# A four-stage model block: in every other channel block GpSimd adds the halves of the last group of weighed scan states, and several tasks of the schedule move

**Profiler page.** The page is one execution under the profiler, slowest core; times in us unless marked ns, Lnnn a source line. Parts: engine busy times, 40 slices in busy tenths (PEclk is TensorE's granted clock), DMA queues, the critical chain, the costliest instruction groups (busy, mean ns, idle before and its releaser), DMA issues.

```text
span 1770.4 us, 21566 instructions
## 1 busy us (share of the span) xinstructions
PE 1651.6 (93%) x6226; PEld 1102.7 (62%) x6226; DVE 1463.1 (83%) x2154; ACT 999.7 (56%) x2122; POOL 896.1 (51%) x683
## 2 busy tenths in 40 slices
PE   8999999999998889999999999999999999888796
PEld 3445444444545578777777777777777777566442
DVE  4778878778886489999899899899899898998245
ACT  3234333433353378788677777786786786775200
POOL 1111111111132267877777677777777777785111
PEclk9999999999999899999999999999999999999889
DMA  8000000100010130300300301202102102300101
GB/s 323 24 13 26 29 19 18 36 19 18 12 38 16 62 111 1 120 1 1 132 1 14 119 1 42 90 0 91 43 1 96 36 1 96 103 1 12 31 30 66
DMA packets 38933, 83.87 MB, mean 47 GB/s; under 512 B 8288, under 2 KB 9568, under 8 KB 38816
## 3 DMA queue, kind: packets, MB, share of 16 engines
q1 hardware_dynamic: 38816, 82.51, 13.8%
HBM read 70.70 MB, written 11.80 MB: 47 GB/s over the span
## 4 chain that ended last, share of the span: by engine, by line
PE 44%; issue 20%; DVE 19%; POOL 13%; ACT 3%; DMA 1%; DVEq 0%; POOLq 0%; SPq 0%; ACTq 0%
PE a_mm L779 12%; DVE c_decay L1544 9%; POOL c_state L1334 9%; PE c_y L1615 8%; PE a_down_bank L822 7%; PE c_front L1647 6%; PE c_front L1662 2%; PE c_back L1714 2%; DVE a_work L434 2%; PE d_out L2158 1%; POOL c_z L1369 1%; POOL c_dtx L1357 1%; POOL c_dt L1355 1%; DVE a_act L500 1%; PE c_back L1662 1%
## 5 line engine op out<-in xcount | busy, mean ns | idle before, releaser
L1334 POOL TENSOR_TENSOR c_state<-c_dtx,c_B_all 128x1024 f32<-128x1024 f32 x256 | 599.4, 2356 | 92.3 <-PE c_y L1615 83.1
L1544 DVE TENSOR_TENSOR_SCAN c_decay<-c_decay,c_state 128x1024 f32<-128x1024 f32 x256 | 586.3, 2290 | 27.7 <-POOL c_state L1334 11.3
L1615 PE MATMUL c_y<-c_state,c_ident 128*128 128x256 f32 x2048 | 492.1, 384 | 23.4 <-DVE c_state L1546 20.6
L1405 ACT ACTIVATE c_decay<-c_dt,c_A_neg 128x256 f32<-128x256 f32 x1024 | 426.0, 463 | 146.4 <-DVE c_state L1546 131.2
L1615 PEld LDWEIGHTS c_y<-c_state,c_ident 128*128 128x128 f32 x2048 | 385.9, 191 | 103.2 <-DVE c_state L1546 31.0
L1546 DVE TENSOR_TENSOR c_state<-c_decay,c_C_all 128x1024 f32<-128x1024 f32 x256 | 313.4, 1224 | 8.8
L1647 PE MATMUL c_front<-c_xnT,c_in_proj 128*128 128x256 f32 x992 | 239.2, 388 | 12.1 <-ACT c_xc L1467 12.1
L1647 PEld LDWEIGHTS c_front<-c_xnT,c_in_proj 128*128 128x128 f32 x992 | 185.4, 192 | 55.8 <-ACT c_xc L1467 16.9
L822 PE MATMUL a_down_bank<-a_w_down,a_actT 128*128 128x512 f32 x352 | 163.7, 615 | 4.1 <-ACT a_actT L709 4.1
L320 POOL TENSOR_TENSOR a_rstd<-a_var_eps,a_minus_half 128x3 f32<-128x3 f32 x22 | 18.8, 854 | 272.7 <-DVEq L548 223.2
L779 PE MATMUL a_mm<-a_w_gate,a_xnT 128*128 128x512 f32 (+1 forms) x384 | 153.4, 556 | 2.0 <-ACT a_xnT L655 2.0
(11 more groups left out here) (265 smaller groups left out, 1854.8 us busy)
## 6 DMA issues: line engine op xcount, KB each, us to landing
c_B_all<-bc_rows SPq DMA_DIRECT2D x32, 512.0 KB, 7.2
c_C_all<-bc_rows SPq DMA_DIRECT2D x32, 512.0 KB, 8.0
a_x_in<-x SPq DMA_DIRECT2D x16, 256.0 KB, 2.7
c_in_proj<-in_proj SPq DMA_DIRECT2D x2, 2048.0 KB, 15.5
a_x_res<-x SPq DMA_DIRECT2D x16, 256.0 KB, 2.7
x_after_router<-a_x_out SPq DMA_DIRECT2D x16, 256.0 KB, 2.1
c_x_in<-x_after_router SPq DMA_DIRECT2D x8, 512.0 KB, 4.1
c_x_res<-x_after_router SPq DMA_DIRECT2D x8, 512.0 KB, 3.6
```

What stands on the lines that cost most here:

```text
L1334: X.tensor_tensor(state[:, g, :].rearrange("p (n l) -> p n l", n=GN), a, B_all[:, parity, g * GN:(g + 1) * GN, :], ALU.mult).then_inc(inpu ...
L1405: last = A.activation(decay[g % 2][:, n, :], dt[:, j % 2, :], ACT.Exp, scale=A_neg[:, j, g * GN + n:g * GN + n + 1])
L1544: V.tensor_tensor_scan(hidden, hidden, state[:, g, :], 0.0, ALU.mult, ALU.add).then_inc(scanned, 1)
L1615: last = T_.matmul(y_bank[j % 2][:, 0:L], ident[:], state[:, g, n * L:(n + 1) * L], start=(g == 0 and n == 0), stop=(g == G - 1 and n == G ...
```

**Old kernel.**

| what | value |
|---|---|
| time, median of 3 runs | 1773.1 us (1770.7 to 1775.76) |
| profiled execution, its own time | 1772.09 us |
| its span | 1770.4 us |
| granted TensorE clock, mean | 0.98 |
| TensorE busy | 1651.6 us (93%) |
| VectorE busy | 1463.1 us (83%) |
| ScalarE busy | 999.7 us (56%) |
| GpSimd busy | 896.1 us (51%) |

**Computes.**

```python
# scan stage; d: 1024 channels, n: 16 states, l: 256 positions, 8 batches
x, z = split(h @ in_proj)                     # 2 x 1024 channels
xc = silu(causal_conv4(x) + conv_b)
dt_r, B, C = rmsnorm of the parts of xc @ x_proj
dt = softplus(dt_r @ dt_proj + dt_bias)
h[l] = exp(dt[l] * A) * h[l-1] + dt[l] * B[l] * xc[l]   # for each d and n
ys[l] = sum over n of h[l] * C[l]
y = (ys + D * xc) * silu(z)
out = y @ out_proj
```

**Modification.** In odd channel blocks GpSimd adds the two halves of the last group's weighed state (`fold`), and TensorE sums two blocks of it in place of four. The last group's sum of every second block stands behind TensorE's other tasks of that slot. Beside it the SiLU of z moves from slot 0 (slot 3 in the first batch) to slot 8, two gating products on GpSimd move to slots 11 and 12, the statistics of the second half of the output rows move from slot 30 to 31, the waits for C move or fall in the first batch, a table load of ScalarE after the first convolution of a batch falls, and the early work of the first batch is cut up otherwise.

```diff
--- before.py
+++ after.py
@@ -637,9 +637,9 @@
             make_mix(last)
             statistics((MIX, mix[:]))
             variances()
-            aside(last, 6)
             roots(TILES + 6)
             norm_mix(last)
+            aside(last, 6)
             aside(last, 7)
             restart()
@@ -961,11 +961,11 @@
 
     PLAN = {
-        0: [("out_part", 0), ("silu_z", 0), ("norm", 0)], 1: [("dt", 2), ("out_part", 1), ("y", -1), ("norm_apply", 0)],
+        0: [("out_part", 0), ("norm", 0)], 1: [("dt", 2), ("out_part", 1), ("y", -1), ("norm_apply", 0)],
         2: [("out_part", 2), ("turn", 0)], 3: [("out", 0), ("turn", 1)], 4: [("x_first", 0), ("weights", 0)],
         5: [("dt", 3), ("x", 0), ("y", 0)], 6: [("conv_first", 0)], 7: [("conv", 0), ("out_scale", 0)],
-        8: [("x_first", 1)], 11: [("conv", 1), ("out_stat", 0)], 9: [("dt", 4), ("x", 1), ("y", 1), ("out_apply", 0)],
-        10: [("conv_first", 1)], 12: [("x_first", 2)],
+        8: [("x_first", 1), ("silu_z", 0)], 9: [("dt", 4), ("x", 1), ("y", 1), ("out_apply", 0)],
+        10: [("conv_first", 1)], 11: [("conv", 1), ("out_stat", 0)], 12: [("x_first", 2)],
         13: [("dt", 5), ("x", 2), ("y", 2)], 14: [("conv_first", 2)], 15: [("conv", 2)],
         16: [("x_first", 3)], 17: [("dt", 6), ("x", 3), ("y", 3)], 18: [("conv_first", 3)],
         19: [("conv", 3)], 20: [("out_part", 4)],
@@ -973,7 +973,7 @@
         23: [("out_part", 6)], 24: [("out", 1)],
         25: [("ssm_apply", 0), ("z_first", 0), ("z", 0), ("y", 5)], 26: [("dt", 8), ("z_first", 1)], 27: [("z", 1)],
         28: [("z_first", 2), ("out_scale", 1)], 29: [("dt", 9), ("z", 2), ("y", 6), ("out_apply", 1)],
-        30: [("z_first", 3), ("z", 3), ("out_store", 0), ("out_stat", 1)], 
+        30: [("z_first", 3), ("z", 3), ("out_store", 0)], 31: [("out_stat", 1)], 
     }
     SLOTS = DC * G
@@ -996,6 +996,12 @@
         for slot, planned in PLAN.items():
             for name, n in planned:
                 TASKS[engine][slot + behind.get(name, 0)].append((name, n))
+
+
+
+    for j, slot, gated in ((0, 5, 11), (1, 9, 12)):
+        TASKS["pool"][slot].remove(("y", j))
+        TASKS["pool"][gated].append(("y", j))
 
     for tasks in TASKS["act"]:
@@ -1072,7 +1078,7 @@
     dt_done, dt_parts, dt_ready = sem("dt_done"), sem("dt_parts"), sem("dt_ready")
     dt_split = sem("dt_split")
     decay_ready, input_ready = sem("decay_ready"), sem("input_ready")
-    scanned, weighed, summed = sem("scanned"), sem("weighed"), sem("summed")
+    scanned, weighed, summed, folded = sem("scanned"), sem("weighed"), sem("summed"), sem("folded")
     y_skip, y_ready = sem("y_skip"), sem("y_ready")
     out_done, y_used = sem("out_done"), sem("y_used")
     stats_out, scales_out, out_normed = sem("stats_out"), sem("scales_out"), sem("out_normed")
@@ -1083,7 +1089,7 @@
 
-    CUTS = (2, 4, 11, 16, 19, 20, 22, 26, 29)
+    CUTS = (2, 4, 10, 14, 17, 18, 20, 26, 29)
     def early(name_of, place):
         first, end = (0, CUTS[0]) if place == "last" else (CUTS[place], CUTS[place + 1])
@@ -1092,9 +1098,11 @@
 
-    OWN_Z = {"pe": ({30: (0,), 31: (1,)}, {0: (2,), 1: (3,)}), "act": ({31: (0,)}, {0: (1,), 1: (2,), 2: (3,)})}
+    OWN_Z = {"pe": ({30: (0,), 31: (1,)}, {0: (2,), 1: (3,)}), "act": ({30: (0,)}, {0: (1,), 1: (2,), 2: (3,)})}
     def own_z(name_of, ahead, slot):
+        if (name_of, ahead, slot) == ("pe", True, 19):
+            return [("own_ssm_first", 0)]
         pairs = OWN_Z[name_of][0 if ahead else 1].get(slot, ()) if name_of in OWN_Z else ()
         halves = ("own_z_first", "own_z") if name_of == "pe" else ("own_z",)
         return [(name, i) for i in pairs for name in halves]
@@ -1116,17 +1124,21 @@
             before, now, after = ((at(d), (parity + d) % 2) for d in (-1, 0, 1))
             for slot in slots:
                 ahead = slot + AHEAD[name_of]
-                if itself if ahead < SLOTS else following:
+                due = itself if ahead < SLOTS else following
+                last_group = name_of == "pe" and slot % (2 * G) == 2 * G - 1
+                if due and not last_group:
                     main(now if ahead < SLOTS else after, ahead % SLOTS // G, ahead % G)
+                if name_of == "pool" and slot % (2 * G) == 2 * G - 1 and itself:
+                    self.fold(now, slot // G)
                 tasks_here = TASKS[name_of][slot]
-                if slots is not ALL:
+                if slots is not ALL and name_of == "act":
+                    tasks_here = own_z(name_of, True, slot) + tasks_here
+                elif slots is not ALL:
                     tasks_here = tasks_here + own_z(name_of, True, slot)
                 elif late_z:
-                    tasks_here = [t for t in tasks_here if t[0] != "silu_z"] + own_z(name_of, False, slot)
-                    if name_of == "act" and slot == 3:
-                        tasks_here = [("own_silu_z", 0)] + tasks_here
+                    tasks_here = tasks_here + own_z(name_of, False, slot)
                 for name, n in tasks_here:
-                    if name not in tasks or (slots is not ALL and name in ("z_first", "z")):
+                    if name not in tasks or (slots is not ALL and name in ("ssm_first", "z_first", "z")):
                         continue
                     if name.startswith("rows"):
                         batch, there = now, itself and isinstance(now[0], int) and now[0] == BATCHES - 1
@@ -1140,6 +1152,8 @@
                         batch, there = after, following
                     if there:
                         tasks[name](batch, n % DC if name in ("y", "dt") else n)
+                if due and last_group:
+                    main(now, slot // G, G - 1)
             if slots[-1] == SLOTS - 1 and "end" in tasks:
                 tasks["end"]()
@@ -1266,7 +1280,6 @@
                 if isinstance(b, int) and b == 0 and g < G - 1:
                     sp.wait_ge(B_loaded[g], 16)
-                    sp.wait_ge(C_loaded[g], 16)
         def out(t, n):
             b, _ = t
@@ -1377,8 +1390,18 @@
             pool.sem_inc(pace, 1)
             X.tensor_tensor(shaped(k, rows_out(b, k)), normed(k), shaped(k, x_res[:, k, :]), ALU.add).then_inc(x_ready, 1)
-        return Batches("pool", pool, main, {
+        def fold(t, j):
+
+            b, _ = t
+            pool.wait_ge(weighed, b * (DC * G) + (j * G + G))
+            pool.sem_inc(pace, 1)
+            X.tensor_tensor(state[:, G - 1, 0:GL // 2], state[:, G - 1, 0:GL // 2], state[:, G - 1, GL // 2:], ALU.add)\
+                .then_inc(folded, 1)
+
+        run = Batches("pool", pool, main, {
             "out_apply": out_apply, "norm_apply": spread_taps, "dt": make_dt, "y": gate_y})
+        run.fold = fold
+        return run
     def scalar(act):
         A = nc.scalar
@@ -1467,7 +1490,8 @@
                 last = A.activation(xc[:, parity, j, :], bank[:, k * L:(k + 1) * L], ACT.Silu,
                                     bias=conv_b[:, j:j + 1])
             last.then_inc(front_read, 1)
-            A.preload_act_table_set(exp_and_ln)
+            if i > 0 or (isinstance(b, int) and b == 0):
+                A.preload_act_table_set(exp_and_ln)
         def z_part(t, i):
             b, parity = t
@@ -1536,13 +1560,15 @@
             b, parity = t
             q = b * (DC * G) + (j * G + g)
-            if j == 0:
-                dve.wait_ge(C_loaded[g], b * 16 + 16)
             dve.wait_ge(decay_ready, q + 1)
             dve.wait_ge(input_ready, q + 1)
             hidden = decay[g % 2][:].rearrange("p n l -> p (n l)")
             V.tensor_tensor_scan(hidden, hidden, state[:, g, :], 0.0, ALU.mult, ALU.add).then_inc(scanned, 1)
             dve.wait_ge(scanned, q + 1)
+            if j == 0:
+                dve.sem_inc(pace, 1)
+                dve.wait_ge(C_loaded[g], b * 16 + 16)
+                dve.sem_inc(pace, 1)
             V.tensor_tensor(state[:, g, :], hidden,
                             C_all[:, parity, g * GN:(g + 1) * GN, :].rearrange("p n l -> p (n l)"), ALU.mult)\
                 .then_inc(weighed, 1)
@@ -1610,10 +1636,15 @@
                 if not isinstance(b, int) or b * DC + j + 1 < BATCHES * DC:
                     pe.wait_ge(dt_split, (b * DC + j + 1) * 3 + 1)
-            pe.wait_ge(weighed, q + 1)
-            for n in range(GN):
+            half = g == G - 1 and j % 2 == 1
+            if half:
+                pe.wait_ge(folded, b * (DC // 2) + j // 2 + 1)
+            else:
+                pe.wait_ge(weighed, q + 1)
+            parts = GN // 2 if half else GN
+            for n in range(parts):
                 last = T_.matmul(y_bank[j % 2][:, 0:L], ident[:], state[:, g, n * L:(n + 1) * L],
-                                 start=(g == 0 and n == 0), stop=(g == G - 1 and n == GN - 1))
+                                 start=(g == 0 and n == 0), stop=(g == G - 1 and n == parts - 1))
             last.then_inc(summed, 1)
         def bank_free(b, task):
@@ -1669,8 +1700,10 @@
```

(6 more changed lines are left out.)

**Predicted.** The prediction took TensorE and VectorE, both nearly full in the scan, to bound the kernel. From 1773 us it took 18 us for the loop and 5 us for the scan's start: 1750 us, range 1736 to 1764 us.

**Outcome.** New time over old: 1.0201, so slower.

The changed kernel takes 1809.6 us (median of 4 runs, 1806.33 to 1811.96) against 1773.76 us before (median of 4; the table above has the first three of them). The ratio is 1.0201, with a 95% interval of 1.0187 to 1.0215: 36 us slower, and outside the forecast range. The profiled execution spans 1809.9 us, at a mean granted TensorE clock of 0.962 (0.980 before).

The account below looks back on a forecast made before the run.

Parts of the forecast that it names:

- TensorE and VectorE are both nearly full, and a gain needs room on both: Scan stage: TensorE busy 191.8 to 196.0 us of each 200, VectorE 184.9 to 189.3; neither waits long for the other.
- The folded sums save 30 us of TensorE: TensorE's group sums: four records in place of eight, 0.95 us less in 32 of the 256 groups, 30 us.
- should stay hidden: Scan loop: GpSimd's input is three groups ahead; TensorE's other task covers the addition in three of four cases; added 1.3 us.
- GpSimd is busy 41 us more: GpSimd in the scan: an addition of 1.27 us in 32 groups, 41 us, with 150 us busy in 200.
- 18 us of gain from VectorE's waits: Scan loop: shorter VectorE waits, less the part that returns as other waits, take 18 us off the kernel.
- The largest term: VectorE's wait for GpSimd's residual add: statistics one slot later, about 3.9 us, remove nearly all of 22 us over seven batches.
- such a return: Loop: part of the gain returns as waits for decay or late sums, as GpSimd and ScalarE get less slack; no size.
- the other term: Wait for the output projection, 7.9 us: shrinks somewhat with the lighter TensorE, worth at most 10 us over the kernel.
- The SiLU of z at a later slot: First batch, scan start: SiLU of z from slot 3 to 8, part of 5 us gained with the dropped wait for C.
- 5 us of gain at the start of the scan: Scan start, VectorE busy 7.8 us of 20: no wait for C and the later SiLU of z give 5 us.
- The slow way that it named: GpSimd stands at the addition, VectorE waits about 0.5 us at 32 places, SiLU holds back decays: 1780 us; slower 0.05.

**Why the prediction was wrong.**

The main cause of the 36 us is a queue, not a load. GpSimd's addition of the halves stands, in GpSimd's own order, behind other work: two products for dt and then the input of three slots later. It began 5.9 us (median) after its data was ready, and TensorE, which was busy 192 to 196 us of each 200 before the change, had to wait for it: 65.4 us in 25 waits between 620 and 1660 us. With the addition put ahead of that one input, nothing else changed, the kernel took 1771.5 us in place of 1809.6 us and those waits came to 15.6 us. Without the addition it took 1773.6 us, and with only the addition and the later sum put into the kernel before, 1823.5 us.

Point by point:

- **TensorE and VectorE are both nearly full, and a gain needs room on both: borne out.** With the addition in the earlier place TensorE is busy 12.9 us less than before the change but idle 11.0 us more, and the kernel is not measurably faster than without the addition (1771.5 and 1773.6 us). Where TensorE waits much, the time grows.
- **The folded sums save 30 us of TensorE: the saving was there, but eaten up.** TensorE has 128 records fewer, yet its busy time over the kernel went only from 1651.6 to 1648.5 us. After most of the waits it runs some records at the lower clock: in the traced case seven took 3.21 us after 2.63 us of idle time, where eight took 1.89 us before it. The mean granted clock fell from 0.980 to 0.962; by an estimate from these two and the spans, 33 us of full-speed clock were lost (0.038 x 1809.9 - 0.020 x 1770.4), near the 27 us by which the busy time fell short. The span grew by 39.5 us: 42.6 us more idle time of TensorE, 3.1 us less busy time. The prediction gave the clock no price.
- **The addition and the later sum "should stay hidden", as GpSimd works three groups ahead and TensorE's other task covers the addition: this step failed.** The prediction compared the duration of the addition (1.27 us, measured 1.268 us) with TensorE's other task of the slot. It left out what stands between the weighed data and the addition in GpSimd's order. In the traced case that was the end of a wait for ScalarE's softplus (2.50 us), the two products for dt (0.72 and 0.73 us) and an input of 2.34 us. The addition began 5.9 us after its data was ready, TensorE's convolution ended 4.6 us after it, and TensorE idled until 7.2 us after it. GpSimd's spare 50 us in 200 do not help if the spare time lies ahead of that place.
- **GpSimd is busy 41 us more: right (39.9 us), and free.** With all 32 additions made in the earlier place the kernel is no slower than without them.
- **18 us of gain from VectorE's waits: failed in size.** The largest term was the wait of VectorE for the residual add, 22 us over seven batches (16.4 us in five is 23 us in seven). It fell as forecast. But VectorE then runs into ScalarE's decays: with the statistics moved alone, 19.7 us of waits went, the waits for decays rose from 7.5 to 18.3 us, and the kernel gained 10.6 us. The prediction named such a return without a price of its own. The wait for the output projection, the other term, shrank from 15.2 to 9.7 us with the addition in its earlier place.
- **The SiLU of z at a later slot: failed.** It was counted as help at the start of the scan. Put into the kernel before, with the gating products and the table load that go with it, it made the kernel 6.9 us slower, with decay waits of 20.9 us in place of 7.5 us and TensorE's waits for the convolved rows up from 12.1 to 22.0 us. The burst of convolution and SiLU on ScalarE at slot 8 comes in every steady batch, and only one batch is the first.
- **5 us of gain at the start of the scan: seen, and lost again.** The first scan starts at 610.4 us in place of 617.3 us. Other kernels with the same early part started it between 608.0 and 615.3 us, those with the early part of the kernel before between 615.7 and 618.5 us; the means differ by 5.8 us. Yet with the addition removed and TensorE's order restored, so that only the moved tasks remain, the kernel took 1771.8 us, not measurably less than before (ratio 0.9991, 0.9975 to 1.0007). The gain of the statistics, the loss of the SiLU and the earlier start would sum to 1764.5 us (1774.0 - 10.6 + 6.9 - 5.8). The missing 7 us have the size of what VectorE idles more between scan and product where its wait for C was moved (7.6 us). That this is their cause was not tested.
- **The slow way that it named: the place was right, the path was not.** It said that GpSimd stands in order at the addition, hands its next inputs over late, and VectorE waits about 0.5 us at each of 32 places beyond what it gains: 1780 us, with little chance. Order on GpSimd was the point. But GpSimd stood at an addition only once (5.1 us), and in the loop VectorE did not wait for its inputs. The addition itself came late, TensorE waited for it, 2.3 to 2.9 us each time, and VectorE waited for TensorE's sums (31.8 us in 24 waits between 620 and 1660 us, 3.3 us before) and for decays (33.8 us, 7.5 us before).

**What to carry to other kernels.**

Before a piece of work goes from a full engine to an idle one, follow the receiver's own instruction order from the moment the data is ready to the moment the piece runs; the queue ahead, not the piece's duration or the engine's busy share, decides who waits. When two engines are nearly full, put what one of them waits for first in the helper's order, and work for later slots behind it. A wait that is removed from one full engine is worth only what the next producer can keep up with.

**What the runs showed of the hardware.**

- A wait of TensorE can cost more than its length: after 2.63 us idle, records came at 0.46 us each (3.21 / 7) in place of 0.24 us (1.89 / 8), at a granted clock of 0.56. This followed 15 of the 26 waits for the addition, of 2.3 to 2.9 us each; after the other 11 the records came at the full clock. The mean granted clock from 1000 to 1200 us fell from 1.00 to 0.95. With the addition in its earlier place 23 of 25 waits, 0.2 to 1.1 us each, were followed by records at the full clock, twelve in 2.86 us after a wait of 0.43 us.
- GpSimd's two-input float32 addition of 512 columns took 1.268 us and the product of 1024 columns 2.357 us, 2.13 ns for each further column. The Trainium skill ("GPSIMD Engine Reference", section 2.1 Instruction dispatch) gives a floor of about 2.5 cycles per element for two inputs, at 1.2 GHz by its section 1, Specifications. By an estimate from these two it is 2.08 ns, and the trace agrees.
- VectorE's scan kept 2.29 us in every kernel, with and without GpSimd's additions beside it.
- Where VectorE's wait for C and two semaphore increments stand between its scan and the product that reads the scan's result, VectorE idles 0.27 us there, behind the scan and not behind a load: 16.4 us of idle time before the 256 products in place of 8.8 us.
